# A gated cross-attention and soft mixture-of-experts layer: first loads split and reordered, contexts transposed in three groups, first keys and values in banks of their own

### What does this kernel compute?

```python
def layer(x, ctx, ...):          # x 8x256x256, ctx 8x120x128, all float32
    x = x + tanh(g_xattn[0]) * xattn(layernorm(x), ctx, Wq, Wk, Wv, Wo, bo)
    x = x + tanh(g_ffn[0]) * soft_moe(layernorm(x), ln_gamma, ln_beta, mu, scale, w1, b1, w2, b2)
    return x

def xattn(q, kv, ...):           # 16 heads of 64, Wq 256x1024, Wk and Wv 128x1024, Wo 1024x256
    qh, kh, vh = split_heads(q @ Wq), split_heads(kv @ Wk), split_heads(kv @ Wv)
    attn = softmax(qh @ kh.T * 64 ** -0.5)
    return merge_heads(attn @ vh) @ Wo + bo

def soft_moe(x, ...):            # 16 experts of 16 slots, hidden width 64
    xn = layernorm(x) * gamma + beta
    logits = (l2norm(xn) * scale) @ l2norm(mu)
    dispatch, combine = softmax(logits, over tokens), softmax(logits, over slots)
    slot_out = gelu((dispatch.T @ xn) @ w1 + b1) @ w2 + b2
    return combine @ slot_out
```

### Which lines change?

It issues the loads in another order and in smaller pieces: the context of batch 0 alone (on ScalarE's queue, the seven others later on SyncE's), Wq in three pieces of 256, 256 and 512 columns, Wk in two halves. The contexts are transposed in groups of 1, 3 and 4 batches. The low part of Wq is made by VectorE for the first piece and by GpSimd for the other two, and ScalarE rounds the third piece behind the first exponentials; GpSimd issues the small loads behind its first subtraction. The first keys go through y_ps and the first values through attn_ps, the first keys are projected ahead of the transposes of x, and two waits in TensorE's start fall away. Semaphore declarations are left out below.

```diff
@@ -198,6 +199,14 @@
+        WQ = (slice(0, 2 * P), slice(2 * P, 4 * P), slice(4 * P, INNER))
+        CTX = ((0, 1), (1, 4), (4, B))
+        def ctx_group(b):
+            return [b < last for _, last in CTX].index(True)
         def k_chunk(i):
@@ -211,13 +220,13 @@
         def _(sp):
-            half = slice(INNER // 2, INNER)
+            sp.dma_start(gates[:, 0:1], g_xattn.partition_broadcast(P)).then_inc(gates_loaded, 16)
             sp.dma_start(x_all[:, 0, :, :], rows(x[0, :, :], P)).then_inc(x0_loaded, 16)
-            sp.dma_start(ctx_all[:, :, :], ctx_kv.rearrange("b m k -> m b k")).then_inc(ctx_loaded, 16)
-            sp.dma_start(wk[:, :], Wk).then_inc(wk_loaded, 16)
+            sp.dma_start(wk[:, 0:INNER // 2], Wk[:, 0:INNER // 2]).then_inc(wk0_loaded, 16)
             sp.dma_start(wv[:, :], Wv).then_inc(wv_loaded, 16)
-            sp.dma_start(wq_raw[:, :, half], rows(Wq, P)[:, :, half]).then_inc(wq_loaded[1], 16)
+            sp.dma_start(wk[:, INNER // 2:INNER], Wk[:, INNER // 2:INNER]).then_inc(wk_loaded, 16)
             sp.dma_start(x_all[:, 1, :, :], rows(x[1, :, :], P)).then_inc(x1_loaded, 16)
+            sp.dma_start(ctx_all[:, 1:B, :], ctx_kv[1:B, :, :].rearrange("b m k -> m b k")).then_inc(ctx_loaded, 16)
             sp.dma_start(x_all[:, 2:B, :, :], x[2:B, :, :].rearrange("b (t p) d -> p b t d", p=P)).then_inc(x_loaded, 16)
@@ -241,16 +250,16 @@
                                base=0, pattern=[[-1, P]], channel_multiplier=1).then_inc(ident_ready, 1)
-            pool.dma_start(bo_t[:, :], bo.partition_broadcast(P)).then_inc(small_loaded, 16)
-            pool.dma_start(scale_t[:, :], scale.partition_broadcast(P)).then_inc(small_loaded, 16)
-            pool.dma_start(gamma[:, :], ln_gamma.partition_broadcast(P)).then_inc(small_loaded, 16)
-            pool.dma_start(beta[:, :], ln_beta.partition_broadcast(P)).then_inc(small_loaded, 16)
-            pool.dma_start(b1_in[:, :], b1).then_inc(small_loaded, 16)
-            half = slice(INNER // 2, INNER)
-            pool.wait_ge(wqh_ready, 2)
-            nc.gpsimd.tensor_tensor(wq_l[:, :, half], wq_raw[:, :, half], wq_h[:, :, half].bitcast(F32),
-                                    ALU.subtract).then_inc(wql_half_ready, 1)
+            for c in range(1, 3):
+                pool.wait_ge(wqh_ready, c + 1)
+                nc.gpsimd.tensor_tensor(wq_l[:, :, WQ[c]], wq_raw[:, :, WQ[c]], wq_h[:, :, WQ[c]].bitcast(F32),
+                                        ALU.subtract).then_inc(wql_rest_ready, 1)
+                if c == 1:
+                    pool.dma_start(bo_t[:, :], bo.partition_broadcast(P)).then_inc(small_loaded, 16)
+                    pool.dma_start(scale_t[:, :], scale.partition_broadcast(P)).then_inc(small_loaded, 16)
+                    pool.dma_start(gamma[:, :], ln_gamma.partition_broadcast(P)).then_inc(small_loaded, 16)
+                    pool.dma_start(beta[:, :], ln_beta.partition_broadcast(P)).then_inc(small_loaded, 16)
+                    pool.dma_start(b1_in[:, :], b1).then_inc(small_loaded, 16)
@@ -330,10 +339,10 @@
         def _(act):
-            half = slice(0, INNER // 2)
-            act.dma_start(gates[:, 0:1], g_xattn.partition_broadcast(P)).then_inc(gates_loaded, 16)
             act.dma_start(gates[:, 1:2], g_ffn.partition_broadcast(P)).then_inc(gates_loaded, 16)
-            act.dma_start(wq_raw[:, :, half], rows(Wq, P)[:, :, half]).then_inc(wq_loaded[0], 16)
+            act.dma_start(ctx_all[:, 0, :], ctx_kv[0, :, :]).then_inc(ctx0_loaded, 16)
+            for c in range(3):
+                act.dma_start(wq_raw[:, :, WQ[c]], rows(Wq, P)[:, :, WQ[c]]).then_inc(wq_loaded[c], 16)
@@ -356,17 +365,18 @@
                 act.wait_ge(ctxT_done, j + 1)
-                copy(ctxT[:, 4 * j:4 * j + 4, :].rearrange("p b m -> p (b m)"), misc_b[:, 0:4 * M]).then_inc(ctxT_ready, 1)
+                first, last = CTX[j]
+                copy(ctxT[:, first:last, :].rearrange("p b m -> p (b m)"), misc_b[:, 0:(last - first) * M]).then_inc(ctxT_ready, 1)
 ...
                 wait(act, scores_done, 2 * c - 2)
-                copy(k_t[:, c % 2, :, :].rearrange("p j m -> p (j m)"), proj_ps[:, 0:4 * M]).then_inc(k_ready, 1)
+                copy(k_t[:, c % 2, :, :].rearrange("p j m -> p (j m)"), (y_ps if c == 0 else proj_ps)[:, 0:4 * M]).then_inc(k_ready, 1)
 ...
                 wait(act, attn_done, 2 * c - 2)
-                copy(v_t[:, c % 2, :, :].rearrange("m j d -> m (j d)"), proj_ps[0:M, :]).then_inc(v_ready, 1)
+                copy(v_t[:, c % 2, :, :].rearrange("m j d -> m (j d)"), (attn_ps if c == 0 else proj_ps)[0:M, :]).then_inc(v_ready, 1)
@@ -452,9 +462,8 @@
             def wq_high(c):
-                n = slice(c * INNER // 2, (c + 1) * INNER // 2)
                 act.wait_ge(wq_loaded[c], 16)
-                copy(wq_h[:, :, n], wq_raw[:, :, n]).then_inc(wqh_ready, 1)
+                copy(wq_h[:, :, WQ[c]], wq_raw[:, :, WQ[c]]).then_inc(wqh_ready, 1)
@@ -465,8 +474,8 @@
             guess1(0)
+            ctxT_copy(0)
             wq_high(0)
-            ctxT_copy(0)
             xT_high(0)
@@ -492,8 +501,11 @@
                 if i == -1:
+                    wq_high(2)
                     ctxT_copy(1)
                     wo_high(0)
+                if i == 0:
+                    ctxT_copy(2)
                 if 0 <= i < 3:
@@ -720,9 +732,8 @@
             norm1(0)
-            half = slice(0, INNER // 2)
             dve.wait_ge(wqh_ready, 1)
-            split(wq_l[:, :, half], wq_raw[:, :, half], wq_h[:, :, half]).then_inc(wql_ready, 1)
+            split(wq_l[:, :, WQ[0]], wq_raw[:, :, WQ[0]], wq_h[:, :, WQ[0]]).then_inc(wql_ready, 1)
             xT_low(0)
@@ -851,10 +862,14 @@
-                pe.wait_ge(ctx_loaded, 16)
-                wait(pe, ctxT_ready, j)
-                for k in range(4):
-                    last = nc.tensor.transpose(misc_b[:, k * M:(k + 1) * M], ctx_all[:, 4 * j + k, :], ident[0:M, 0:M])
+                first, last_b = CTX[j]
+                if j > 0:
+                    pe.wait_ge(ctx_loaded, 16)
+                    pe.wait_ge(ctxT_ready, j)
+                else:
+                    pe.wait_ge(ctx0_loaded, 16)
+                for k in range(last_b - first):
+                    last = nc.tensor.transpose(misc_b[:, k * M:(k + 1) * M], ctx_all[:, first + k, :], ident[0:M, 0:M])
                 last.then_inc(ctxT_done, 1)
@@ -864,7 +879,7 @@
                     pe.wait_ge(k_ready, k_chunk(i - 3) + 1)
-                if v_chunk(i - 3) is not None:
+                if v_chunk(i - 3) is not None and v_chunk(i - 3) > 0:
                     pe.wait_ge(v_ready, v_chunk(i - 3) + 1)
@@ -876,17 +891,17 @@
                 b, j = divmod(c, 2)
-                pe.wait_ge(ctxT_ready, b // 4 + 1)
+                pe.wait_ge(ctxT_ready, ctx_group(b) + 1)
                 for k in range(4):
                     w = slice((4 * j + k) * P, (4 * j + k + 1) * P)
-                    last = nc.tensor.matmul(proj_ps[:, k * M:(k + 1) * M], wk[:, w], ctxT[:, b, :], start=True, stop=True)
+                    last = nc.tensor.matmul((y_ps if c == 0 else proj_ps)[:, k * M:(k + 1) * M], wk[:, w], ctxT[:, b, :], start=True, stop=True)
                 last.then_inc(k_done, 1)
 ...
                 b, j = divmod(c, 2)
-                pe.wait_ge(ctxT_ready, b // 4 + 1)
-                nc.tensor.matmul(proj_ps[0:M, :], ctxT[:, b, :], wv[:, 4 * j * P:4 * (j + 1) * P], start=True, stop=True)\
+                pe.wait_ge(ctxT_ready, ctx_group(b) + 1)
+                nc.tensor.matmul((attn_ps if c == 0 else proj_ps)[0:M, :], ctxT[:, b, :], wv[:, 4 * j * P:4 * (j + 1) * P], start=True, stop=True)\
                     .then_inc(v_done, 1)
@@ -997,13 +1012,11 @@
             transpose_ctx(0)
+            pe.wait_ge(wk0_loaded, 16)
+            project_k(0)
             xT(0)
-            pe.wait_ge(wk_loaded, 16)
-            project_k(0)
-            pe.wait_ge(k_ready, 1)
             pe.wait_ge(wql_ready, 1)
             project_q(0)
-            pe.wait_ge(q_ready, 1)
             pe.wait_ge(wv_loaded, 16)
@@ -1016,11 +1029,14 @@
                 if i < ND - 2:
-                    if i == 0:
-                        pe.wait_ge(wql_half_ready, 1)
+                    if i <= 0:
+                        pe.wait_ge(wql_rest_ready, i + 2)
                     project_q(i + 2)
                 if i == -1:
+                    pe.wait_ge(wk_loaded, 16)
                     transpose_ctx(1)
+                if i == 0:
+                    transpose_ctx(2)
                 if i >= 1:
@@ -1035,7 +1051,7 @@
                     pe.wait_ge(musq_ready, 1)
-                    pe.wait_ge(ctxT_ready, 2)
+                    pe.wait_ge(ctxT_ready, 3)
                     for c in range(DC):
```

(5 more changed lines are left out.)

### What did one profiled run look like?

The page is one execution under the profiler, slowest core; times in us unless marked ns, Lnnn a source line. Parts: engine busy times, 40 slices in busy tenths (PEclk is TensorE's granted clock), DMA queues, the critical chain, the costliest instruction groups (busy, mean ns, idle before and its releaser), DMA issues. The chain is left out here.

```text
span 347.7 us, 7344 instructions
## 1 busy us (share of the span) xinstructions
PE 310.0 (89%) x2573; PEld 267.0 (77%) x2573; DVE 210.9 (61%) x520; ACT 237.3 (68%) x880; POOL 115.3 (33%) x116
## 2 busy tenths in 40 slices
PE   0598999999999999999999999999998866469796
PEld 0466878898888889898989898888977755359795
DVE  1335558876786778577865986585478236311664
ACT  3319787886987879688968887887778542436121
POOL 4026553253533333342335242534243322020000
PEclk9999999999999999999999999999999896669999
DMA  5960000000000000000000000000006500000034
GB/s 158 367 211 2 1 2 3 1 2 0 2 3 2 2 2 1 2 2 1 3 2 0 3 0 2 2 2 2 0 3 137 108 0 3 0 1 2 0 104 139
DMA packets 10005, 11.07 MB, mean 32 GB/s; under 512 B 720, under 2 KB 9104, under 8 KB 9968
## 3 DMA queue, kind: packets, MB, share of 16 engines
q1 hardware_dynamic: 9201, 9.68, 9.7%
q10 hardware_dynamic: 560, 0.53, 0.6%
q0 software_dynamic: 208, 0.40, 0.3%
HBM read 8.51 MB, written 2.10 MB: 31 GB/s over the span
## 5 line engine op out<-in xcount | busy, mean ns | idle before, releaser
L259 POOL TENSOR_TENSOR prob<-prob,prob_rec 128x480 f32<-128x480 f32 x64 | 64.1, 1011 | 147.9 <-DVE prob_rec L633 147.9
L378 ACT ACTIVATE prob<-scores_ps,neg_max 128x120 f32<-128x120 f32 x256 | 88.3, 379 | 3.1 <-DVE neg_max L622 3.0
L378 ACT ACTIVATION_READ_ACCUMULATOR prob<-scores_ps,neg_max 128x1 f32 x256 | 57.8, 226 | 0.0
L622 DVE TENSOR_REDUCE neg_max<-scores_ps 128x8 f32<-128x960 f32 x32 | 36.9, 1153 | 25.8 <-PE scores_ps L902 25.6
L339 ACT ACTIVATE attn_h<-attn_ps 128x512 fp32r<-128x512 f32 x32 | 19.1, 597 | 32.9 <-PE attn_ps L924 32.9
L838 PE MATMUL y_ps<-wo_h,attn_h 128*128 128x256 f32 x128 | 37.1, 290 | 4.9 <-DVE attn_l L566 4.8
L339 ACT ACTIVATE probT<-probT_ps 120x512 f32<-120x512 f32 x64 | 38.3, 599 | 4.4 <-PE probT_ps L913 4.4
L913 PE MATMUL probT_ps<-ident,prob 128*120 128x128 f32 x256 | 40.5, 281 | 0.0
L838 PE MATMUL proj_ps<-xT_h,wq_h 128*128 128x256 f32 x128 | 39.4, 307 | 0.8 <-ACT k_t L339 0.8
L902 PEld LDWEIGHTS scores_ps<-k_t,q_t 64*128 64x128 f32 x512 | 31.9, 191 | 9.0 <-issue 8.0
L902 PE MATMUL scores_ps<-k_t,q_t 64*128 64x120 f32 x512 | 37.9, 289 | 1.0 <-ACT prob L378 1.0
(11 more groups left out here) (150 smaller groups left out, 697.3 us busy)
## 6 DMA issues: line engine op xcount, KB each, us to landing
out_dram<-out_t SPq DMA_DIRECT2D x8, 256.0 KB, 2.1
x_all<-in_x_dram SPq DMA_DIRECT2D x1, 1536.0 KB, 15.9
slot_in<-in_L_xattn_Wo_dram SPq DMA_DIRECT2D x1, 1024.0 KB, 17.9
w_t<-in_L_ffn_w_dram SPq DMA_DIRECT2D x1, 1024.0 KB
x_all<-in_x_dram SPq DMA_DIRECT2D x2, 256.0 KB, 8.0
slot_in<-in_L_xattn_Wq_dram ACTq DMA_DIRECT2D x1, 512.0 KB, 10.5
wk<-in_L_xattn_Wk_dram SPq DMA_DIRECT2D x1, 512.0 KB, 10.8
wv<-in_L_xattn_Wv_dram SPq DMA_DIRECT2D x1, 512.0 KB, 12.1
```

Of the source, the lines that this page charges most:

```text
L259: nc.gpsimd.tensor_tensor(pr, pr, prob_rec[:, i % 2, u, :, :].unsqueeze(3).broadcast_to([P, 2, NT, M]), ALU.mult).then_inc(prob_ready, 1)
L378: last = nc.scalar.activation(prob[:, i % 2, u, h, t, :], scores_ps[:, h, j:j + M], ACT.Exp, bias=neg_max[:, i % 2, h, u, t:t + 1], accum_ ...
L622: V.tensor_reduce(neg_max[:, i % 2, :, :, :].rearrange("p h u t -> p h (u t)"), scores_ps[:, :, 0:4 * M].rearrange("p h (j m) -> p h j m", ...
```

### How fast was the old version?

| what | value |
|---|---|
| time, median of 3 runs | 348.86 us (346.68 to 350.86) |
| the profiled execution: its own time, its span | 349.5 us, 347.7 us |
| TensorE matmul busy | 310.0 us, 89% of the span |
| ScalarE, VectorE, GpSimd busy | 237.3, 210.9, 115.3 us |

### What was predicted before the run?

TensorE was taken to set the pace after the first 30 us. A 4.6 us lead at the first scores shrinks to about 1.4 us behind the late subtraction; 1 to 1.4 us last, giving 347.6 us, range 345.2 to 350.0.

### Did it help?

Run time went down by 1.2%.

The changed kernel takes 345.35 us, the median of 16 runs (343.9 to 349.13), against 350.49 us (346.68 to 354.35) for the kernel before in as many runs. The ratio is 0.9878, with a 95% interval of 0.9849 to 0.9907: faster by 1.2%, or about 4.3 us. The two medians lie 5.1 us apart; the ratio leaves out executions in the slower of the chip's two states, of which the kernel before had more. The profiled execution took 346.56 us with a span of 344.7 us.

The account below looks back on a forecast made before the run.

Parts of the forecast that it names:

- the gain can only come from the head: First 30 us of the span: only idle or slow TensorE time there can be saved; afterwards TensorE is busy 99.78 of 100 us.
- the first query projection comes 3.7 us earlier, at 13 us: Head: with smaller Wq and Wk pieces and one context loaded first, the projection starts near 13 us instead of 16.70.
- the first scores come at 17.8 us, 4.6 us earlier: Head, behind the projection: values follow at once instead of after 0.78 us, so scores start at 17.8 us instead of 22.37.
- the late subtraction opens a hole of 3.3 us: Behind the first exponentials: rounding (1.05 us) and GpSimd's subtraction (2.37 us) precede the first normalisation, leaving TensorE a 3.3 us hole.
- the hole lowers TensorE's clock: Behind the first exponentials: the 3.3 us hole slows TensorE, then about 351 us; slower by over 1% had chance 0.1.
- The net of 1.0 to 1.4 us: From the first transposes of prob (28.4 us instead of 29.77) to the end: saturated TensorE carries this remaining lead.

### Why was the prediction right in direction and too small in size?

The main cause first. The changed kernel is 1.2% faster because its scores of duo 1 start 7.4 to 8.0 us earlier (21.31 and 20.64 us in two profiles, 28.68 before), while 4.5 us of that are lost again at once: from the scores of duo 1 to those of duo 2 it takes 9.9 us instead of 5.4, as TensorE waits 3.07 us for GpSimd's late subtraction and works at a granted clock of 0.51 behind that wait. What is left of this lead (how much earlier than before a stage starts), 3.2 to 3.95 us at duo 4, stays to the end of the loop, and fits the measured 4.3 us. The forecast was 347.6 us, a gain of 1.3 us or 0.4%; a third of what was measured.

- **That the gain can only come from the head, and is kept from there: right.** TensorE is busy for 99.79 of 100 us in the middle of the loop, and in one pair of profiles the lead is 3.95 us at duo 4 and 4.0 us at duo 29 (3.2 us at both in the second profile).
- **That the first query projection comes 3.7 us earlier, at 13 us: too small.** It came 5.3 us earlier, at 11.4 us. The estimate still put a load at the end of that chain. The first piece of Wq and the first half of Wk were there by 7.0 us, and what came last was the chain from x over normalisation, the first keys on TensorE (7.05 us), the transposes of x behind them (8.88 us) and the two copies of these.
- **That the first scores come at 17.8 us, 4.6 us earlier: this is the term of the sum that was mis-sized most; it measured 6.5 and 7.1 us** (15.91 and 15.25 us). Beside the projection's start, it is the step behind it: 4.5 and 3.9 us from projection to scores where 5.7 were needed before and 4.8 were forecast. With the banks and the fallen waits put alone into the kernel before, that step took 4.17 us, 1.0 us of the saving by the bank and the wait and 0.5 us by the clock, and the kernel took 346.9 us, a ratio of 0.9948 (0.9913 to 0.9984).
- **That the slow clock of the head would stay with the same work: not considered, and wrong.** The first scores ran at full clock and took 1.16 us instead of 2.07, which makes the lead 7.4 to 8.0 us at duo 1. In three kernels with the same start, changed only behind it, they took 1.61 to 1.68 us, and the lead at duo 1 was 6.5 to 6.75 us: this term varies by more than 1 us, and is above the forecast each time.
- **That the late subtraction opens a hole of 3.3 us, a wait in TensorE for the first normalisation: right as a mechanism and in size.** TensorE waited 3.07 us. (Before, it did not wait there: that normalisation, begun at 27.45 us, was done before the scores of duo 1 began at 28.68 us.) With the third piece of Wq rounded ahead of the loop, the wait was gone, the step from duo 1 to duo 2 fell from 9.9 to 5.8 us, and the kernel took 343.76 us, ratio 0.9836 (0.9773 to 0.9899), which by itself is not clear of the 0.9878.
- **That the hole lowers TensorE's clock was named, but only as the way to a slower kernel, and left out of the sum.** It happened: 0.51 of the clock from 25 to 28.2 us. With 26 useless transposes put in the hole the clock stayed at 1.00 and the step took 8.42 us, so the slow clock costs 1.4 to 1.5 us there (0.8 us of it still show at duo 4). Lost from duo 1 to duo 2 in all: 3.0 + 1.5 = 4.5 us, not 3.3.
- **The net of 1.0 to 1.4 us: too small,** as two errors met: the lead was forecast 2.8 to 3.4 us too small (4.6 instead of 7.4 to 8.0) and the loss 1.2 us too small, so that each hid part of the other. That 345.35 us still lies in the range of 345.2 to 350.0 us, by 0.15 us, is luck in part: the range reached only 1.0% below the 348.86 us of the kernel before that were known, and the measured gain is 1.2%. A gain of more than 1% had been given a chance of only 0.2.

Which part of the change is worth what: the loads alone, without the banks, took 348.04 us, ratio 0.9987 (0.9942 to 1.0032), although their scores of duo 0 and 1 were 4.9 us ahead; from duo 1 to 2 they needed 10.7 us and had no lead left. The loads are worth 4.9 us up to there, and the late subtraction that comes with their three pieces takes them all, by its wait and the slow clock behind it. What is left in the changed kernel is what the banks, the early keys and the fallen waits add on top: between the profile of the loads alone and the second one of the whole change, 0.5 us at the projection, 1.15 us from there to the scores, 0.9 us from the scores of duo 0 to those of duo 1, and 0.75 us less lost in the hole. The last two come with the moments at which the clock changes, which vary from execution to execution, so this split is good to about 1 us. The banks and fallen waits put alone into the kernel before gave 2.4 us at duo 4, beside 0.85 us by a load that landed earlier. What the bank, the fallen wait and the early keys are worth each was not separated. The ratios of the two halves alone multiply to 0.9935 against 0.9878 for the whole; their intervals do not tell whether the rest is interplay or noise.

### What carries over to other kernels?

Where a load is cut into pieces so that the first can be used early, follow the last piece as well: the preparation of that piece has to be done in time that its engine has free, and an engine that works in order must not meet it just before its first critical task. When what a chain waits for is brought forward, look for what comes last then, and size the gain by that, not by a share of the old wait. And a wait of some 3 us in TensorE has to be charged with what the clock costs behind it, here half as much again at the next stage.

### What did the runs show of the hardware?

- The clock of TensorE fell behind a wait of 3.07 us in the three profiles that have this wait, and in the first of them stayed at the 1.2 GHz level for about 3 us of full work (granted clock 0.51 from 25 to 28.2 us, 1.00 from there); 3.06 us of useless transposes in the same place kept it at 1.00. The Trainium skill, page "TensorE: Matmul & The Clock Gate", section "What's actually happening", says that a hardware monitor gates the clock between just these two levels by how busy TensorE has recently been; these runs agree.
- In the head, the matmuls of 256 columns took 0.41 us in every kernel and 0.28 us later, but the granted clock in the profile's windows reads 1.00 throughout the head (1.00 from 16 to 20 us in the kernel before, where the projection ran at 0.41 us). The same matmuls took 0.41 us where that column reads 0.51, from 25 to 28.2 us. So in the head the durations of the matmuls tell the clock, and the column does not.
- The moment of the rise is not fixed by the program: in two executions of one kernel it came during the first values in one (1.22 us for them) and behind them in the other (1.91 us), worth 0.66 us at the first scores. The same page and section say that the monitor's timing is not reset when a kernel starts, so that the moment moves between runs; the two profiles agree.
- Yet the program seems to have a part in it. In the two kernels in which TensorE stood still for 0.78 us ahead of the first values (the one before, and the loads alone) the scores of duo 0 ran slow throughout, at 2.07 and 2.04 us. In the six profiles without that wait they took 1.16 us three times and 1.61 to 1.68 us three times. No run changes this wait alone, so that it delays the rise is not shown; if it does, 0.4 to 0.9 us of the gain at duo 1 belong to its removal and not to chance.
- In the tail, too, the moment at which the clock rises moves between executions. From 306 to 320 us, this is the changed kernel in its first profile and then in its second:

```profile
306.00:320.00 14.00, 13.22 (x98) 12.89 (x98) 2.07 (x3) 6.87 (x18) 0.00 (x0) 0.81 0.00 1
```

```profile
306.00:320.00 14.00, 13.22 (x118) 12.88 (x117) 3.46 (x5) 6.87 (x18) 0.00 (x0) 1.00 0.01 1
```

At 0.81 and 1.00 of the clock, the spans of these executions were 344.7 and 342.9 us, though the first was 0.76 us ahead in the loop. A difference of 2 us between two single spans says nothing here.
